# One fold less in a tail, and two weight slices loaded in halves at other tiles

### Which function is being tuned?

```python
x = x + _L0_conv_ref(_gn(x), W_res, b_res, fw0, fw1)     # x: 8 x 256 x 256 x 64, f32
x = x + _L1_conv_ref(_gn(x), kernel_re, kernel_im)
# L0: silu(irfft2(modes 16 + 16 by 16 of rfft2(X), mixed by fw0 / fw1) + X @ W_res + b_res)
# L1: irfftn(modes 16 + 16 by 17 of rfftn(X), mixed by kernel_re + i kernel_im)
# _gn: 32 groups of 2 channels, mean and variance over the image
```

### What was edited?

The tail's folded units are 9 and 12, where they were 9, 12 and 15. Which squares of a unit go to which engine stays as it was. The first two weight slices of layer 1 are loaded as two halves of 64 partitions each (0.5 MB), after the `xt` of tiles 22, 23, 26 and 27, where they were loaded whole after tiles 27 and 29. The semaphores of these two slots count 32 for their first use.

```diff
-    def __init__(self, t, tag, slots, dram, early):
+    def __init__(self, t, tag, slots, dram, early, halved=0):
+        self.halved = halved
...
+    def load_half(self, eng, r, half):
+        rows = slice(half * (P // 2), (half + 1) * (P // 2))
+        eng.dma_start(self.slots[r][rows], self.dram[r][rows]).then_inc(self.loaded[r], 16)
+
     def arrived(self, eng, r):
-        eng.wait_ge(self.loaded[r % self.SLOTS], 16 * (r // self.SLOTS + 1))
+        s = r % self.SLOTS
+        eng.wait_ge(self.loaded[s], 16 * (r // self.SLOTS + 1 + (s < self.halved)))
...
-    W1_AT = {3 * QT + 3: 0, 3 * QT + 5: 1}
+    W1_AT = {2 * QT + 6: (0, 0), 2 * QT + 7: (0, 1), 3 * QT + 2: (1, 0), 3 * QT + 3: (1, 1)}
...
-        mine = range(UG) if n in folded.units and n < UNITS - 1 else range(0, UG, 2)
+        mine = range(UG) if n in folded.units else range(0, UG, 2)
...
-    folded = Folded(nc, t, folds, [n for n in range(UNITS) if n < QT or n % 3 == 0],
+    folded = Folded(nc, t, folds, [n for n in range(UNITS) if n < QT or n in (QT + 1, QT + 4)],
...
-                weights.load(sync, W1_AT[n])
+                weights.load_half(sync, *W1_AT[n])
...
-        for r in range(len(W1_AT), weights.early - 1):
+        for r in range(weights.halved, weights.early - 1):
...
-        weights1 = Weights(t, "w1", slots(...), d["w1"], ring1.shape[1])
+        weights1 = Weights(t, "w1", slots(...), d["w1"], ring1.shape[1], halved=2)
```

More of the change, by code:

```diff
@@ L1281, in build @@
         weights0 = Weights(t, "w0", slots(ring0[:, 4:6], ring0[:, 0:4], late0), d["w0"], 6)
-        weights1 = Weights(t, "w1", slots(ring1[:, 3:5], ring1[:, 0:2], ring1[:, 5:7], ring1[:, 2:3], of_u), d["w1"], ring1.shape[1])
+        weights1 = Weights(t, "w1", slots(ring1[:, 3:5], ring1[:, 0:2], ring1[:, 5:7], ring1[:, 2:3], of_u), d["w1"], ring1.shape[1], halved=2)
         a, c, e = (t.stack.enter_context(Tiles(nc, n)) for n in "ace")
```

### Where does the old version spend its time?

The page is one execution under the profiler, slowest core; times in us unless marked ns, Lnnn a source line. Parts: engine busy times, 40 slices in busy tenths (PEclk is TensorE's granted clock), DMA queues, the critical chain, the costliest instruction groups (busy, mean ns, idle before and its releaser), DMA issues.

```text
span 352.4 us, 7269 instructions; the slowest of 8 cores (344.5 to 352.4 us)
## 1 busy us (share of the span) xinstructions
PE 282.6 (80%) x2884; PEld 203.7 (58%) x2884; DVE 201.9 (57%) x402; ACT 190.4 (54%) x375; POOL 61.0 (17%) x90
## 2 busy tenths in 40 slices
PE   0767888777776999999999998899976476998790
PEld 0122323466665898999977876733476375765440
DVE  0223334454220775676688887499754224899991
ACT  0556777342110774665658888489632113777730
POOL 0000500110000401222100000000110002799940
PEclk9999999989685655999999999899989988568955
DMA  6999999999997003566565569084359990599996
GB/s 150 310 338 344 341 343 346 348 335 315 328 346 257 1 0 121 179 189 217 194 194 179 181 225 304 9 309 171 122 190 314 332 358 8 212 362 357 351 356 269
DMA packets 17773, 86.38 MB, mean 245 GB/s; under 512 B 2432, under 2 KB 3148, under 8 KB 11468
## 3 DMA queue, kind: packets, MB, share of 16 engines
q1 hardware_dynamic: 16704, 85.21, 71.2%
q10 hardware_dynamic: 1036, 0.71, 0.7%
HBM read 69.13 MB, written 16.78 MB: 244 GB/s over the span
## 4 chain that ended last, share of the span: by engine, by line
PE 48%; DMA 20%; DVE 14%; issue 7%; SPq 6%; ACT 2%; POOL 0%; DVEq 0%; ACTq 0%; POOLq 0%
PE k_banks L956 15%; DMA k_x<-in_x 11%; PE k_banks L651 10%; SPq L464 6%; DMA late_ring<-in_w 6%; DVE k_x L1200 5%; DMA p_xt<-in_xt 4%; PE k_banks L855 4%; PE k_banks L1152 3%; PE k_banks L828 3%; PE k_banks L208 3%; PE k_banks L220 2%; PE k_banks L628 2%; PE k_banks L229 2%; PE k_banks L355 2%
## 5 line engine op out<-in xcount | busy, mean ns | idle before, releaser
L956 PE MATMUL k_banks<-k_wscaled,p_xt 128*128 128x128 f32 x512 | 71.1, 294 | 2.4 <-DMA p_xt<-in_xt 2.2
L956 PEld LDWEIGHTS k_banks<-k_wscaled,p_xt 128*128 128x128 f32 x512 | 66.7, 207 | 4.8 <-issue 2.8
L208 PE MATMUL k_banks<-k_x,k_rows_h 128*64 128x512 f32 x168 | 42.4, 627 | 21.9 <-DMA k_x<-in_x 21.1
L1067 DVE TENSOR_TENSOR k_x<-k_x,k_banks 128x1024 f32<-128x1024 f32 x32 | 39.0, 1220 | 27.8 <-ACT k_banks L1013 27.8
L1013 ACT ACTIVATE k_banks<-k_banks 128x1024 f32<-128x1024 f32 x32 | 32.3, 1008 | 32.7 <-PE k_banks L855 32.5
L516 ACT ACTIVATE first_squares<-k_x 128x1024 bf16<-128x1024 f32 x32 | 33.5, 1048 | 17.8 <-DMA k_x<-in_x 17.8
L1200 DVE TENSOR_TENSOR k_x<-k_x,k_banks 128x1024 f32<-128x1024 f32 x32 | 38.2, 1216 | 2.9 <-PE k_banks L1152 2.5
L532 DVE COPY w_rows<-k_banks 128x512 f32<-128x512 f32 x16 | 11.1, 692 | 44.3 <-PE k_banks L208 44.3
L1152 PE MATMUL k_banks<-p_g,k_inv_h 102*128 102x512 f32 x64 | 30.8, 574 | 5.8 <-DVE p_g L1190 3.0
L208 PEld LDWEIGHTS k_banks<-k_x,k_rows_h 128*64 128x64 f32 x168 | 10.5, 140 | 40.4 <-issue 22.8
L1002 ACT ACTIVATE f_squares<-k_x 128x512 bf16<-128x512 f32 x52 | 32.0, 621 | 0.0
(11 more groups left out here) (108 smaller groups left out, 383.2 us busy)
## 6 DMA issues: line engine op xcount, KB each, us to landing
w_ring<-in_w SPq DMA_DIRECT2D x27, 1024.0 KB, 14.3
k_x<-in_x SPq DMA_DIRECT2D x16, 1024.0 KB, 30.1
p_xt<-in_xt SPq DMA_DIRECT2D x32, 512.0 KB, 3.8
out<-k_x SPq DMA_DIRECT2D x32, 512.0 KB, 5.2
late_ring<-in_w SPq DMA_DIRECT2D x4, 1024.0 KB, 17.2
m_w<-in_w SPq DMA_DIRECT2D x2, 1024.0 KB, 9.8
first_raw_sel<-in_sel ACTq DMA_DIRECT2D x1, 310.0 KB
f_cols<-in_cols_w SPq DMA_DIRECT2D x1, 132.0 KB, 4.1
```

Of the source, the lines that this page charges most:

```text
L208: mm = self.nc.tensor.matmul(self.pd(n)[RP * a:RP * (a + 1)], self.k["rows_h"][:, j * RP:(j + 1) * RP], src(a, j), start=(j == 0), stop=(j ...
L956: nc.tensor.matmul(by_column[:, :, 2 * i:2 * i + 2], xt[:, slot(n), (i * J + j) * P:(i * J + j + 1) * P], k["wscaled"][:].rearrange("p (o ...
L1067: nc.vector.tensor_tensor(here, here, z[:, n % 2].rearrange("p j (c w) -> p j c w", w=WB), ALU.add).then_inc(added, 1)
```

### How fast was the old version?

| what | value |
|---|---|
| median time | 355.83 us |
| profiled execution: time, span of its slowest core | 354.24 us, 352.4 us (core 1) |
| spans of cores 0 to 7 | 349.2, 352.4, 347.9, 344.5, 346.5, 348.6, 347.3, 349.8 us |
| busy on core 1: PE, DVE, ACT | 282.6, 201.9, 190.4 us |
| core 1, 200 to 211 us (tiles): PE busy, DMA share, GB/s | 11.00 us, 0.65, 210 |
| core 1, 211 to 221 us (last tiles): PE busy, DMA share, GB/s | 8.25 us, 0.86, 292 |
| core 1, 221 to 230 us: PE busy, granted clock, DMA share | 7.95 us, 0.81, 0.01 |
| core 1, 230 to 244 us (tail): PE busy, DVE busy, ACT busy | 14.00, 12.74, 12.37 us |
| core 1, 258 to 290 us (mix of layer 1): PE busy, DMA share, GB/s | 21.75 us, 0.88, 300 |

### Did it help?

The edit hardly moved the run time (+0.46%).

The changed kernel took 356.06 us at the median of 43 runs, the kernel before 354.59 us at the median of 42 runs beside it. The ratio is 1.0046, 95% interval 1.0029 to 1.0063: about 1.6 us slower, where 355.83 us to 353.5 us was forecast, 2.3 us faster. The profiled execution took 353.63 us.

A forecast was written before the change was run, and what follows sets the result against it. TensorE was taken to pace the late tiles, VectorE to end the tail last, the weight stream to pace the mix. On the slowest core 3.9 + 0.6 = 4.5 us, cut to 2.3: 353.5 us, range 351.3 to 356.3.

The forecast's parts named there:

- I expect the xt stall to vanish: Second half of the tile stage, slowest core: the xt wait goes away with earlier 0.5 MB weight loads, 3.9 us on that core.
- strongest way to the other side: Tiles 22 to 27: loads of 64 partitions run slower and stall xt on every core, about 358.5 us; no separate chance.
- The clock term: Tile stage, slowest core: TensorE slower after its stop, 1.4 us on the slow tile and about 0.5 after it.
- The fold: Tail: unit 15 loses its 2.34 us VectorE fold, TensorE takes 0.35 us longer; last copy about 0.6 us sooner.
- The discount: Whole kernel: 2.3 us taken of 4.5, as next cores gain about 1 and cores reaching the mix together share bandwidth.
- what is gained ahead of layer 1's mix is kept behind it: Layer 1's mix: the weight stream sets the pace and starts once row 0 is mixed, so the tail's gain stays.

### Why was the prediction wrong?

The measured time, 356.06 us, lay inside the range of 351.3 to 356.3 us, but only because the range reached past the time before; the kernel became slower by 0.46% (0.29 to 0.63%), about 1.6 us, and the forecast was 2.3 us faster.

**Main cause.** The first two weight slices of layer 1 are loaded in two halves each, between the `xt` slices of the tiles. Each half held 64 neighbouring partitions, 0 to 63 or 64 to 127, and such loads move fewer bytes while the DMA engines are just as busy. In the stretch where they run, from 185 to 215 us, a full DMA share (GB/s divided by the busy share of the DMA engines) moved 261 GB/s after the change, against 340 before it and 338 with whole slices at the new places. The `xt` slices stand behind them in the same queue, and TensorE, which sets the pace there, stopped for 16.9 us in sum over the eight cores, against 4.7 before. The stops grew by 12.2 us over eight cores, 1.5 us a core, and the tail gave 0.4 us back; these leave 1.1 us of the 1.6 us by which the kernel became slower, and the rest is not accounted for. With the same half sizes at the same places but every second partition in a half, the kernel took 356.0 us where the change took 359.3 us on the same chip, a ratio to the kernel before of 0.9961 (0.9924 to 0.9998) against 1.006 (1.0031 to 1.009), and the stops fell from 18.5 to 0.4 us.

**The step that failed: "I expect the xt stall to vanish".** The prediction held that weights asked for a few tiles sooner, 0.5 MB at a time, would no longer delay an `xt` slice. It counted only bytes and places, as if half a slice took half the time of a whole one. The old stop of 2.03 us at tile 30 did go away, but stops from tile 23 on took its place (tiles 23, 24 and 27 on the slowest core), up to 2.8 us each and up to 4.5 us on one core. The count of bytes and places itself held: with whole slices at the new places one stop of 0.8 us was left on eight cores, and the ratio was 0.997. The prediction named the failing case as its strongest way to the other side, loads of 64 partitions that run slower and stall `xt`, at 358.5 us; it was given too little weight. The direction and the mechanism were those; the size was smaller at the new places (1.6 us), and larger where the same halves stood at the old places, late in the tiles: there the ratio was 1.0107.

The Trainium skill, SBUF — State Buffer, section "Door 1: The DMA port swizzle", has the rule for this: which of 16 ports a partition is reached through depends on bits 2 to 4 and bit 6 of its number, so that partitions 0 to 63 lie behind eight ports only, as do 64 to 127. By that rule every second partition reaches all sixteen, and both sides of it agree with the runs: slow with neighbours, at the rate of whole slices (333 against 338 GB/s for a full share) with every second one. The page gives 196 GB/s for partitions 0 to 63 and 328 for all 128 in a load of 1 MiB. No run here measured a half load by itself, as the stretches hold `xt` slices too, and no trace here shows the ports themselves; the two ways to halve a slice also read memory in different patterns, and no run takes these apart.

**The clock term.** The prediction added 1.4 and 0.5 us for TensorE running slower after its stop: before the change sixteen matmuls took 3.21 us after a stop of 2.03 us, with the granted clock of that core at 0.61 from 221 to 225 us (much of it at the lower level, 1.2 GHz), and at 1.00 on the seven others. The price was somewhat too high even there. Sixteen matmuls behind a stop at full clock have 2.02 us, not the 1.79 us that was subtracted, so these lost 1.2 us. The two matmuls behind them took 0.85 us in the chain of waits of that core where full clock has 0.48, so they lost 0.4 us (start us, us, what):

```profile
224.49 0.85 PE k_banks L855 x2
```

That makes 1.6 us instead of 1.9. And after the change stops of 2.28 to 2.75 us were followed by sixteen matmuls in 2.02 us, at a granted clock of 1.00. The profile of a second series of the changed kernel had a stop of 2.97 us with 2.02 us behind it on one core, and one of 2.61 us with 3.47 us behind it on another; with the halves at the old places a stop of 1.91 us was followed by 3.50 us and one of 2.93 us by 3.75 us. So a stop of this length may or may not lower the clock, and the 1.9 us cannot simply be added to the price of a stop.

**The fold.** The last folded unit of the tail lost its fold on VectorE, and 0.6 us was forecast for it. That was right in direction and half as large again as measured: the last copy moved up by 0.58 us as forecast (0.6), but the start of the mix by only 0.4 us, 28.8 to 28.4 us from the tail's first unit, on all cores. The 0.35 us that this unit takes longer on TensorE unfolded were seen, but TensorE's own column sums, ten matmuls in 2.05 us without a gap, now end last there. With this edit alone the kernel took 357.16 us beside 357.01, a ratio of 1.0006 (0.9976 to 1.0037), so this gain is shown in the stretch, not in the time.

**The discount.** The prediction took 2.3 us out of a sum of 4.5 because one core's stop is not the whole kernel's. That was sound, and even too little: with the stops nearly gone (whole slices at the new places, halves by columns, every second partition) the kernel gained 0.3 to 0.4%, 1.1 to 1.4 us, with intervals that reach to nothing or nearly so. The runs show one reason: which core is slowest changes from run to run. In the 51 runs of the kernel before beside the experiments each of the eight cores was the slowest at least once and none more than 10 times, so the 3.9 us read from one core of one profile were never the kernel's. The stops before the change come to 0.6 us a core (4.7 / 8), which with 0.4 us of the tail is 1.0 us, near the gain.

The prediction also held that what is gained ahead of layer 1's mix is kept behind it. That stays open: from the first matmul of the mix to the end of the span the mean of 8 cores was 93.7 us before and 93.4 us after, but 94.5 to 96.2 us in the three kernels that had nearly no stops, one profile of each and on another chip. It does not explain the loss, as the changed kernel on that chip has 94.4 us there.

### What carries over to other kernels?

When a transfer is cut to fit between others, cut it along the bytes of each partition, or take every second partition; here a cut into the lower and upper 64 partitions saved nothing and held up the slices behind it. In a queue that a pacing engine depends on, price a load by its rate as well as its size, and look for it in the trace as GB/s against DMA share: more share for the same bytes is a load that runs badly. Before one core's stop is put into a sum, look whether that core is the slowest in other runs too. And a rival that can be written down in one sentence with a mechanism deserves a real chance.

### What did the runs show of the hardware?

- Loads of 64 neighbouring partitions took the rate for a full DMA share from 338 to 340 GB/s down to 252 to 261, in a stretch of 30 us where they were only 2 MB of some 7; loads of 64 alternate partitions kept 333.
- Halves by columns gave 310, a little under whole slices, without a cost in time that could be measured.
- A stop of 2.03 us on TensorE was followed by sixteen matmuls in 3.21 us (granted clock 0.81 over the next 9 us), one of 2.93 us by 3.75 us, but others of 2.3 to 3.0 us by 2.02 us at full clock. The length of the stop does not tell them apart, and what does stays open.
